# Attention scores in four row strips at once, masks added by TensorE, Q and K projected transposed, decay sums spread by DMA, in an AdaLN + SSD + attention + MoE block

### What is the reference?

```python
# SSD: decay between two positions of a block of 64, from sums of A along time
cs = jnp.cumsum(A, axis=-1)
Lmat = jnp.exp(tril(cs[..., :, None] - cs[..., None, :]))
Y_diag = jnp.einsum('bcln,bcsn,bhcls,bcshp->bclhp', C, B, Lmat, X)
# attention
q = (x @ wq).reshape(B, S, HEADS, HEAD_DIM).transpose(0, 2, 1, 3)      # 16 heads of 8
k = (x @ wk).reshape(B, S, HEADS, HEAD_DIM).transpose(0, 2, 1, 3)
v = (x @ wv).reshape(B, S, HEADS, HEAD_DIM).transpose(0, 2, 1, 3)
q = q * cos + _rotate_half(q) * sin
k = k * cos + _rotate_half(k) * sin
scores = jnp.einsum('bhqd,bhkd->bhqk', q, k) * scale
scores = jnp.where(causal, -jnp.inf, scores)
attn = jax.nn.softmax(scores, axis=-1)
out = jnp.einsum('bhqk,bhkd->bhqd', attn, v)
# MoE: top 2 of 8 experts
eo = jnp.einsum('txh,xhd->txd', silu(g) * u, wd)
```

### What was edited?

- Scores: Cs and Cp each become three steps in place of twelve. A step fills four banks, one for each strip, and issues the four strips' matmuls in turn (strip 0, 1, 2, 3, then the next head group).
- Mask: TensorE adds it, as a product of the identity with a mask tile in float32r (IDR, MASKR); 64 more matmuls over the eight sequences.
- Row maxima: one tensor_reduce a bank (96) in place of one tensor_tensor_reduce a head (256).
- Q and K are projected transposed (channels on partitions) with the weights' columns permuted, and their rotated halves are projected too; the 256-wide rotary step follows in that layout. The high and low parts are then copied to the strips by 24 DMAs a sequence, in place of 16 transposes and four evictions. The projection's input is scaled by the RMS before it, V after.
- Decay sums: one transpose and a DMA to DRAM, and then for each sequence a DMA that broadcasts its rows to all partitions; POOL subtracts and clips. The two matmuls with UP a sequence are gone.
- HX is gone (H2 holds it), the modulation's signs are done two sequences at a time, and K = 64 operands are widened to 128.
- The order of steps on every engine and of the banks is new.

```diff
                 ORDER = {
-                    "pe": "Cp4-6 Cp5-6 Cqk0-5 Bcb-2 Cp6-6 Cpv0-6 Cp7-6 Cp8-6 Cs0-5 Cp9-6 Cs1-5 Cp10-6 Cs2-5 "
-                          "Cp11-6 Cpv1-6 Cpv2-6 Drk-7 Cs3-5 Cpv3-6 Cqk1-5 Cov0-6 Cov1-6 Bseg1-2 Cs4-5 Cs5-5 "
-                          "Cot-6 Cs6-5 Aconv1-1 Cwo-6 Aconv2-1 Cs7-5 Cs8-5 Cs9-5 Bst-2 Bhxt-4 Cs10-5 Bhn-3 "
-                          "Cs11-5 Bqkv0-4 Bqkv1-4 Aconv0 By0-2 Cm-5 Dxt-6 By1-2 Bw3-3 Dlg-6 Bxt-1 Asums-1 "
-                          "Bseg0-1 Cp0-5 Cp1-5 Cp2-5 Cp3-5",
-                    "act": "Adt Bxt-4 Asums-4 Bseg0-4 Cp0-8 Cp1-8 Cp2-8 Cp3-8 Cp4-8 Cqk0-7 Cp5-8 Cp6-8 Cp7-8 "
-                           "Cp8-8 Cp9-8 Cp10-8 Cp11-8 Dex-9 Cpv0-8 Cpv1-8 Cpv3-8 Cqk1-7 Bseg1-4 Cot-8 Aconv1-3 "
-                           "Dsq-8 Aconv2-3 Bsq-6 Bhxt-6 Bst-4 Dxr-8 Bqkv0-6 Bqkv1-6 Bhn-5 Aconv0-2 Cm-7 Dxt-8 "
-                           "Bv-6 Bsplit-6 Bsplit1-6 Bct-3",
-                    "dve": "Afix Adt Drt-8 Bcb-3 Bx1-5 Cs0-6 Drt1-8 Cs1-6 Cs2-6 Dps-8 Cs3-6 Dps1-8 Bhn-4 Cov0-7 "
-                           "Cov1-7 Cs4-6 Cs5-6 Cs6-6 Cwo-7 Cmod-7 Bx2-5 Cs7-6 Dve-7 Aout0-2 Cs8-6 Bsq-5 Cs9-6 "
-                           "Cs10-6 Cs11-6 Cm-6 Brope-5 Brope1-5 Brope2-5 Aout1-2 By0-3 Aout2-2 By1-3 Bmod-4 "
-                           "Bw3-4 By2-3 Bstat-4 Bhv-3 Cqk0-5 Bhv1-3",
-                    "pool": "Bsplit-9 Bsplit1-9 Cp0-10 Cp1-10 Cp2-10 Bw3-8 Cp3-10 Bst-6 Cp4-10 Cp5-10 Cp6-10 "
-                            "Cp7-10 Dsc2-12 Bhv-7 Dsc3-12 Dsc0-11 Dsc1-11 Bseg0-6 Dpw-10 Bsq-8 Bseg1-6 Ag0-5 "
-                            "Ag1-5",
-                    "sp": "Cm-12 Bw3-12 Bfill",
+                    "pe": "Bqkr-5 Cot-8 Asums Dxt-9 Bhn-4 Cm-6 Cpv2-7 Aconv2-2 Bst-3 Bw3-4 Cwo-8 Dlg-9 Cp0-6 Acst "
+                          "Cpv3-7 By0-3 Drk-9 Cp1-6 Cov0-7 Cs0-5 Bv-5 By1-3 Cp2-6 Cov1-7 Aconv0-1 Cs1-5 Aconv1-1 "
+                          "Cpv0-6 Cs2-5 Bxt-2 Bhxt-4 Cpv1-6 Bcb-2 Bqk-4",
+                    "act": "Bseg0-4 Adt Bseg1-4 Cot-9 Bhn-5 Cm-7 Asums Bsplit-6 Aconv2-3 Bst-4 Dxt-10 Ce0-7 Ce1-7 "
+                           "Dsq-9 Ce2-7 Dex-10 Cpv3-8 Ce3-7 Ce4-7 Ce5-7 Ce6-7 Ce7-7 Bv-6 Bsq-5 Acst-1 Ce8-7 Ce9-7 "
+                           "Aconv0-2 Ce10-7 Bhs-5 Ce11-7 Bct-3 Cpv0-7 Bhxt-5 Aconv1-2 Dxr-9 Cpv1-7 Bxt-3",
+                    "dve": "Bstat-3 Adt By0-2 Aout1-1 Dps-8 Aout2-1 Cov0-6 Bx1-3 Afix Bx2-3 Cx0-4 Cx1-4 Cx2-4 Cx3-4 "
+                           "By1-2 Bsq-3 By2-2 Cov1-6 Bhv-2 Cx4-4 Cx5-4 Cx6-4 Cx7-4 Bhv1-2 Dps1-8 Cx8-4 Cx9-4 Cx10-4 "
+                           "Bhn-2 Cx11-4 Bcb-1 Cm-4 Cmod-6 Brope-3 Brope1-3 Brope2-3 Cwo-6 Aout0 Drt-7 Bmod-1 Drt1-7 "
+                           "Bw3-2 Dve-6",
+                    "pool": "Bseg1-1 Dsc2-8 Bsplit-3 Bw3-2 Dsc3-8 Dpw-6 Cp0-4 Cp1-4 Cp2-4 Ag0 Cp3-4 Cp4-4 Cp5-4 Bsq-2 "
+                            "Bhv-1 Dsc0-7 Ag1 Cp6-4 Bst Dsc1-7 Bseg0 Cp7-4",
+                    "sp": "Cm-10 Bfill-9 Acst Bw3-7 Bhi-9 Acs-6 Blo-9",
                 }
 
...
                 BANKS = (
-                    "seg1-2 st-2 d-6",
-                    "pv0-6 qkt3-5 ot-6 s9-5 conv0 p2-5",
-                    "cb-2 s1-5 s6-5 hn-3 p1-5",
-                    "p6-6 s2-5 ov1-6 conv2-1 s10-5 y1-2 p3-5",
-                    "p4-6 s0-5 pv1-6 qkt2-5 s4-5 s7-5 s11-5 mt-5 w3-3",
-                    "p5-6 p9-6 ov0-6 wo-6 hxt-4 qkv0-4 xt-1",
-                    "qkt0-5 p8-6 p11-6 s3-5 s5-5 qkv1-4 p0-5",
-                    "qkt1-5 p7-6 p10-6 pv2-6 conv1-1 s8-5 y0-2 seg0-1",
+                    "sums d-9 s2-5 ov1-7 conv1-1",
+                    "hn-4 w3-4 p5-6 v-5 p11-6 pv1-6",
+                    "conv2-2 p1-6 cst p4-6 s3-5 s7-5 hxt-4 qk-4",
+                    "pv2-7 ov0-7 p8-6 s6-5 s8-5 cb-2",
...
-                    def b_qkv(t):
+                    def b_qk(use, first):
                         def step(b, p):
                             pe.wait_ge(hxt_ev.sem, hxt_ev.at(b, 1))
-                            free(f"qkv{t}", b)
-                            pe.matmul(BANK[f"qkv{t}"][:, 0:3 * D], HXT[:, t, :], WQKV, start=True, stop=True
-                                      ).then_inc(qkv_ps.sem, 1)
+                            if b == 0:
+                                pe.wait_ge(mod_fix, 1)
+                            free(use, b)
+                            for i in range(2):
+                                last = pe.matmul(BANK[use][:, i * L:(i + 1) * L],
+                                                 WQKV[:, (first + i) * D:(first + i + 1) * D],
+                                                 HXT[:].rearrange("p t d -> p (t d)"), start=True, stop=True)
+                            last.then_inc(qkv_ps.sem, 1)
                         return step
 
...
-                    def c_qkt(t):
+                    def b_v(b, p):
+                        pe.wait_ge(hxt_ev.sem, hxt_ev.at(b, 1))
+                        free("v", b)
+                        for t in range(T):
+                            last = pe.matmul(BANK["v"][:, t * D:(t + 1) * D], HXT[:, t, :], WQKV[:, 4 * D:5 * D],
+                                             start=True, stop=True)
+                        last.then_inc(qkv_ps.sem, 1)
+
+                    def c_s(part):
                         def step(b, p):
-                            pe.wait_ge(qk_lo.sem, qk_lo.at(b, 2))
-                            for qk in range(2):
-                                n = 2 * t + qk
-                                free(f"qkt{n}", b)
-                                for g in range(NG):
-                                    last = pe.transpose(
-                                        BANK[f"qkt{n}"][:, g * 128:(g + 1) * 128],
-                                        QS[:, t, qk, 4 * g:4 * g + 4, :].rearrange("p h r -> p (h r)")
-                                        .bitcast(F), IDENT)
-                                last.then_inc(qkt_ps.sem, 1)
-                        return step
-
-                    def c_s(n):
-                        def step(b, p):
-                            pe.wait_ge(qkt_a.sem, qkt_a.at(b, 1 if n < 4 else 3))
-                            pe.wait_ge(qkt_d.sem, qkt_d.at(b, 1))
-                            free(f"s{n}", b)
-                            j, t, gs = score_block(n)
-                            w = 128 * (t + 1)
-                            rows = slice(32 * j, 32 * j + 32)
-                            for i, g in enumerate(gs):
-                                last = pe.matmul(BANK[f"s{n}"][:, i * w:(i + 1) * w],
-                                                 QT[p][rows, g, t * 128:(t + 1) * 128], KT[p][rows, g, 0:w],
-                                                 start=True, stop=True)
-                            last.then_inc(s_ps.sem, 1)
+                            if part == 0:
+                                pe.wait_ge(qk_in.sem, qk_in.at(b, 24 * DMA))
+                            if b == 0:
+                                pe.wait_ge(marks, 2)
+                            for j in range(NJ):
+                                free(f"s{part * NJ + j}", b)
+                                if part == 0:
+                                    pe.matmul(BANK[f"s{j}"][:], IDR[:],
+                                              MASKR[:].unsqueeze(1).to_broadcast([128, NG, 128]),
+                                              start=True, stop=False)
+                            for i in range(NG if part == 0 else 2):
+                                for j in range(NJ):
+                                    _, t, gs = score_block(part * NJ + j)
+                                    w = 128 * (t + 1)
+                                    rows = slice(32 * j, 32 * j + MROW)
+                                    last = pe.matmul(BANK[f"s{part * NJ + j}"][:, i * w:(i + 1) * w],
+                                                     QT[p][rows, gs[i], t * 128:(t + 1) * 128],
+                                                     KT[p][rows, gs[i], 0:w], start=(part > 0 and i == 0),
+                                                     stop=(part == 0 and i == NG - 1))
+                                    if part == 0 and i == NG - 1:
+                                        last.then_inc(s_ps.sem, 1)
+                            for j in range(NJ if part else 0):
+                                pe.matmul(BANK[f"s{part * NJ + j}"][:].rearrange("p (g l) -> p g l", g=2)[:, :, 128:256],
+                                          IDR[:], MASKR[:].unsqueeze(1).to_broadcast([128, 2, 128]),
+                                          start=False, stop=True).then_inc(s_ps.sem, 1)
                         return step
 
...
-                    def c_p(n):
+                    def c_p(r):
                         def step(b, p):
-                            j, r = divmod(n, 3)
                             pe.wait_ge(m_dma.sem, m_dma.at(b, 2 * DMA))
-                            free(f"p{n}", b)
-                            rows = slice(32 * j, 32 * j + 32)
```

(167 more changed lines are left out.)

261 lines of the change are left out of this document (121 added, 140 removed).

### What does the profiler show before the change?

One profiled execution on the slowest core, in us unless ns is written; L12 is line 12 of the kernel. 1 busy time (PEld: TensorE's weight loads), 2 busy tenths in 40 slices (PEclk: granted clock), 3 DMA queues, 4 the chain that ended last, 5 costly groups with the idle time before them and its releaser, 6 DMA issues. The chain is left out here.

```text
span 501.8 us, 9885 instructions
## 1 busy us (share of the span) xinstructions
PE 405.4 (81%) x2778; PEld 324.7 (65%) x2778; DVE 307.5 (61%) x1247; ACT 245.5 (49%) x586; POOL 213.4 (43%) x248
## 2 busy tenths in 40 slices
PE   1796799589999999989999897968420799999940
PEld 1455587367778787867776675746220799999940
DVE  3525258688979888597798566471535254544526
ACT  1375445235858577375573646435160444555410
POOL 1211341533625547347464342523419059644430
PEclk9998799699999898796997676575755699999985
DMA  8203655000000000000000000006031111221116
GB/s 307 90 0 109 220 182 171 3 0 3 4 2 3 9 8 3 22 5 13 11 5 23 3 17 10 13 11 255 32 125 43 44 47 47 66 58 55 35 41 240
DMA packets 20996, 29.28 MB, mean 58 GB/s; under 512 B 2322, under 2 KB 17816, under 8 KB 20560
## 3 DMA queue, kind: packets, MB, share of 16 engines
q1 hardware_dynamic: 18240, 21.59, 12.9%
q0 software_dynamic: 2272, 4.43, 2.7%
q10 hardware_dynamic: 432, 2.62, 1.5%
HBM read 14.38 MB, written 14.25 MB: 57 GB/s over the span
## 5 line engine op out<-in xcount | busy, mean ns | idle before, releaser
L1332 DVE CUSTOM_DVE_ANT_0 JUNK<-bank,PACK 128x128 f32<-128x128 f32 (+1 forms) x256 | 75.2, 352 | 17.7 <-PE bank L891 17.7
L1125 ACT ACTIVATE PT<-bank 128x512 f32<-128x512 f32 x96 | 51.4, 607 | 17.2 <-PE bank L917 16.6
L1655 POOL DMA_INDIRECT rows_by_token<-YB,IDX x39 | 38.1, 977 | 47.9 <-DVE YB L1782 43.3
L1521 POOL TENSOR_SCALAR_AFFINE_SELECT PT<-PT 128x512 f32<-128x512 f32 x64 | 40.1, 635 | 33.8 <-ACT PT L1125 33.4
L917 PE MATMUL bank<-QT,KT 32*128 32x256 f32 (+1 forms) x256 | 43.5, 348 | 4.3 <-DMA QT<-MT 2.6
L277 POOL DMA_INDIRECT rows_by_expert<-XR,POS x32 | 32.1, 1004 | 34.4 <-DVE POS L271 28.2
L917 PEld LDWEIGHTS bank<-QT,KT 32*128 32x128 f32 x256 | 36.4, 240 | 12.5 <-issue 8.1
L891 PE MATMUL bank<-KT,QT 32*128 32x128 f32 (+1 forms) x256 | 43.2, 324 | 1.6 <-DVE MX L1332 1.0
L891 PEld LDWEIGHTS bank<-KT,QT 32*128 32x128 f32 x256 | 32.0, 209 | 11.5 <-issue 8.3
L1793 DVE TENSOR_TENSOR GU<-bank,SG 128x384 f32<-128x384 f32 x39 | 21.8, 558 | 27.7 <-ACT SG L1709 20.5
L768 PE MATMUL bank<-HTH,VH 128*128 128x256 f32 x96 | 32.7, 341 | 3.9 <-issue 3.9
(11 more groups left out here) (243 smaller groups left out, 1028.3 us busy)
## 6 DMA issues: line engine op xcount, KB each, us to landing
rows_by_expert<-EMPTY SPq DMA_DIRECT2D x8, 1040.0 KB, 5.4
XB<-rows_by_expert SPq DMA_DIRECT2D x39, 65.0 KB, 1.8
CW<-in_convw SPq DMA_DIRECT2D x4, 576.0 KB, 10.6
YL<-rows_by_token SPq DMA_DIRECT2D x4, 512.0 KB, 5.4
RAW<-in_wg SPq DMA_DIRECT2D x1, 1536.0 KB, 6.8
RAW<-in_wu SPq DMA_DIRECT2D x1, 1536.0 KB, 9.9
WD<-in_wd ACTq DMA_DIRECT2D x1, 1536.0 KB, 6.7
X<-in_x ACTq DMA_DIRECT2D x2, 512.0 KB, 7.1
```

Of the source, the lines that this page charges most:

```text
L1125: nc.scalar.activation(to, of, ACT.Exp, scale=AD ** -0.5).then_inc(p_ev.sem, 1)
L1332: last = nc.vector.tensor_tensor_reduce(out=JUNK[:, n % 2, i * w:(i + 1) * w], in0=BANK[f"s{n}"][:, i * w:(i + 1) * w], in1=MASK[:, 256 - ...
L1521: nc.gpsimd.affine_select(out=block, in_=block, compare_op=ALU.is_ge, fill=0.0, base=0, pattern=[[0, NG], [1, 128]], channel_multiplier=-1 ...
L1655: nc.gpsimd.indirect_dma_start(out=yt, out_offset=bass.IndirectOffsetOnAxis(ap=IDX[c % NX][:, j:j + 1], axis=0), in_=YB[i % NYB][:], in_of ...
```

### How fast was the old version?

| | before |
|---|---|
| median of 3 runs | 496.56 us (492.45 to 498.32) |
| span of the profiled execution | 501.8 us |
| PE busy in it | 405.4 us (81%) |
| PEld busy | 324.7 us (65%) |
| DVE busy | 307.5 us (61%) |
| ACT busy | 245.5 us (49%) |
| POOL busy | 213.4 us (43%) |

### What was expected?

The prediction took TensorE to bound the sequence loop: 42 us removed and 42 us saved on scores, less 24 us for masks and 5 us for projections, some 55 us, of which 33 us reach the end: 463 us, range 438 to 494.

### Faster or slower?

Run time went up by 22.9%.

The changed kernel takes 608.73 us (median of 4 runs, 605.78 to 609.55), the kernel before 497.44 us beside it (492.45 to 507.38). The ratio is 1.2288, with a 95% interval from 1.2189 to 1.2387: 23% slower. The ratio leaves out executions of a second, slower state, among which are the one of 507.38 us and, by its span of 501.8 us, the profiled execution of the kernel before, so that differences between the two profiles come out some 6 us too small.

The account below looks back on a forecast made before the run.

Parts of the forecast that it names:

- TensorE bounds the sequence loop: In the sequence loop, TensorE was taken as the bound, busy 45.9 to 49.7 of each 50 us; VectorE next.
- The proviso: In the sequence loop, TensorE's time counts only as long as no other engine or wait takes its place; no size given.
- the price of the copies: Before each sequence's scores, 24 small DMA copies lengthen the chain; sized only for a slower outcome, at 3 us a sequence.
- its case for slower: In the loop, strips don't overlap, TensorE saves only 13 us, copies cost 3 us a sequence: about 508 us; slower 0.12.
- its main sum: TensorE's loop work, removed less added: some 55 us less, of which 33 us was expected to reach the end.
- TensorE's sum: In the loop, 42 us removed, 42 us less for scores, 24 us masks and 5 us projections added: some 55 us less.
- Transposes and decay matmuls: On TensorE in the loop, Q and K transposes (23.5 us) and decay matmuls (18.8 us) removed, together 42 us.
- The scores' saving: At the scores, four strips in turn use different rows of TensorE's array, halving 87 us: 42 us less.
- The masks: On TensorE in the loop, 64 mask products added at about 0.37 us each: 24 us.
- Over half of the sum reaches the end: For the whole kernel, a bit over half of TensorE's 55 us was expected as gain: 33 us.
- the longer pipeline: At the ends of the loop, two more rounds of pipeline; a few us in the slower outcome, otherwise unsized.
- The clock: In the loop, TensorE's granted clock, 0.76 to 0.96, may fall where four strips work at once; no size given.

### Why was the prediction wrong?

It forecast 463 us, 33 us faster, and the kernel became 111 us slower.

The main cause: 24 small DMA copies for each sequence, which spread Q and K to the strips of partitions, issued by one engine (SyncE) one after another at 0.70 us each, 17.6 us in a row with one more DMA among them, and the scores waiting for the last. TensorE waited 119 us in all for them, 14.9 us a sequence, and the period of the loop over the sequences rose from 30.4 to 43.4 us. With 8 copies in place of 24 the kernel took 520.5 us, 0.69 us less for each copy left out; with an eighth of the bytes and all 24 copies it took 603.5 us; with no copies from the third sequence on 491.5 us. So it is the number of issues, not the bytes.

Point by point:

- "TensorE bounds the sequence loop" held for the kernel before (199.8 of 210 us busy from 120 to 330 us) and was carried over to the kernel after. There it is busy 130.8 of the same 210 us, and 178.3 with no copies from the third sequence on. The proviso, that no other wait takes its place, is what broke.
- The step that failed is the price of the copies. The prediction put their wait at 3 us a sequence, and that only in its case for slower; its main sum has no term for it. It measured 14.9 us. It treated 24 copies as one latency. The two DMAs of the maxima in the kernel before take 0.52 us each to issue; 24 of them by that row are 12.5 us in a row, four times the 3 us. This row stands in the trace before and was not used. What the wait became is the row of issues and the last landing less TensorE's other work beside them: in the sequence looked at 17.6 + 1.7 - 7.0 = 12.3 us.
- TensorE's sum came near its size, in part by luck. Transposes and decay matmuls went (42 us as forecast). The scores' busy time fell from 86.7 to 38.1 us (49 against 42 forecast; the two wide rows hold 54.2 of the 87 us, more than the half that the prediction read). The masks cost 32.8 us against 24, because they are 96 products and not the 64 counted for it: each sequence has 4 of 512 columns and 8 of 256. At the forecast's own 0.37 us each 96 would be 35.5 us. The projections rose by 10 us against 5 (15.5 to 25.9 us). By these rows 48 us are saved against 55. TensorE's whole busy time fell by 23 us, and by 43 us without the copies. The clock is a part of the difference: the same 128 products of the SSD step (XT with EL) took 270 ns each before, 345 ns after and 307 ns without the copies. The rest was not followed.
- The scores' saving does not need the four strips in turn, which was the reason given for it. With the scores a round later, issuing the products of a step strip by strip, in place of in turn, left their busy time at 36.1 against 35.3 us, where the kernel before had 86.7. That other steps no longer come between them does not explain it either: before, 16 products in a row (two strips, eight each) took 1.72 us, while afterwards 16 products of 128 columns took 0.70 us and 8 of 256 columns 0.52 us even strip by strip. Two differences are left: a strip's products now come by two or four before the next strip's, in place of up to eight, and an operand has 24 and 26 rows in place of 32. Neither was tested alone, so the cause of this saving stays open.
- "Over half of the sum reaches the end", 33 us, was too much even without the copies: that kernel is 8 us faster than before, 1.9% (1.1 to 2.8%), for 43 us less work on TensorE. Its profile shows where the gain went. The seven periods of the loop took only 16.6 us less, with TensorE idle for 31.7 of 210 us, and from the last maxima to the experts it took 62.6 us in place of 53.8. There the longer pipeline shows, which the prediction named and gave no number: 9 us.
- The clock did fall: its mean from 120 to 330 us was 0.83 before, 0.72 after and 0.80 without the copies (means of stretches at its two levels, 1.2 and 2.4 GHz). That it falls where four strips work at once, as the prediction feared, is not what the runs show: with the scores a round later it was 0.75 with the strips in turn and 0.75 strip by strip. In the changed kernel the low level follows the waits: after 12.3 us of idle time the four mask products took 2.07 us and the convolution's products of 256 columns behind them 0.41 us each (1.2 GHz), and further on in the same round 0.28 us each (2.4 GHz). The Trainium skill (TensorE: Matmul & The Clock Gate, What's actually happening) says that the slow level is the default and that activity releases it; this stretch agrees. Idle time is not the whole of it, though. In the kernel before the mean fell from 0.96 to 0.76 while TensorE stayed busy for 46 to 50 us of each 50, and with eight copies it was 0.73 although TensorE was busy 170.5 of 210 us. So the clock is not shown to be a result of the waits alone; what is shown is that the loss of 111 us is gone when the copies are.

The Trainium skill (DMA: Bandwidth & Descriptors, Issuing engines are not separate DMA queues) says that issuing from several engines saves only sequencer time, "usually small relative to the DMA itself". Here it was the larger part: with Q's copies issued by SyncE and K's by ScalarE the row of issues fell from 17.6 to 9.9 us and the kernel by 34.5 us, to 574.2 us, while in the changed kernel the last copy had landed within 1.7 us of the end of its issue. The Trainium skill's page Perfetto Trace Analysis (What "DMA-bound" means) lists an issuing sequencer that is solid with DMA slices as a bound of its own; this case agrees for the 17.6 us in which SyncE only issues, and the DMA engines were 14 to 21% busy in the loop.

Moving the chain in the order of steps was not enough by itself: with all scores a round later the kernel took 574.1 us (mean period 36.0 us). TensorE's wait for the copies was gone, but SyncE now waited 73.9 us for the second scores of the sequence two before to free QT and KT, and issued only then. The DMA that broadcasts the decay sums stood in the same queue behind 16 copies; GpSimd waited 77.0 us for it, and TensorE's products with V need what GpSimd makes next. The rounds were 43 to 46 us long up to the last broadcast and 30 to 35 us after it.

### What carries over to other kernels?

Count DMA issues like instructions of an engine: a layout change done as many small copies costs its number times the issue time of one (read it from the DMA of the trace before that is nearest in kind), in a row, on one queue, whatever its bytes. Lay that row beside the work that the waiting engine has in its order between producer and consumer. If it is longer, the loop's period grows by the difference for every round, and moving the consumer later helps only as far as there are buffers for it, and only if nothing else that the loop needs soon stands in the same queue behind the copies.

### What did the runs show of the hardware?

- A 32 KB copy from SBUF to SBUF (32 rows of 1 KB) held SyncE for 0.67 us; with 128 bytes a row it held it as long (2.82 us for four against 2.81), and on ScalarE's queue too (0.68 us). The broadcast of 512 KB from DRAM held it 0.44 us. So in these runs the length of an issue did not follow the bytes.
- Two engines issued at the same time at almost the full rate each: 12 copies in 9.3 us on ScalarE and 12 with one more in 9.9 us on SyncE.
- Products issued strip by strip, four of each strip, overlapped as well as products of strips in turn: 16 products of 128 columns took 0.70 us from first start to last end when issued strip by strip, and 0.67 us in turn.
